# Right halves of V made late, w1 reloaded in halves, accumulations of tile 0 moved, maxima negated in the reduction and token sums on TensorE

## The edit

Right halves of V are made later for 8 blocks of seq 0 (5, 7, 9, 11 to 15) and 9 of seq 1 (1, 3, 4, 5, 7, 9, 10, 11, 13). They stand at named places: before and after the landmark matmuls, and between the steps of the third stage; block 1's and 3's of seq 1 stand at the end of the loop before. Those inside the third stage are copied out of PSUM by VectorE, the others by ScalarE. The first load that overwrites Wv's slot waits for the last of them. The sums over 32 tokens of seq 1 are made on TensorE by matmuls with a 128x4 selector, as those of seq 0 already were, and VectorE copies 32 columns of the result; before, VectorE reduced the whole transposed block. Maxima are negated by the reduction itself, the quantization scale takes two steps less, and in the loop the softmax steps stand between the norm steps. The first half of w1's reload waits for half of its slot to be read only. The accumulations of x and bo into tile 0's output are issued around seq 1's landmark matmuls, all eight before the third stage; before, they were issued one by one along the third stage. Casts and transposes of weights in the first stage stand one or two blocks earlier.

The diff, cut to its core:

```diff
 N_SP1 = 8
-PLAIN = {2: (4,), 5: (5,), 8: (6,), 9: (7,), 10: (8,), 11: (9,), 12: (10,), 13: (11,)}
-CAST = {7: 8, 10: 10, 13: 12, 14: 14, 15: 16, 16: 18, 17: 20, 18: 22}
-WKT0 = {15: (0,), 16: (1, 2), 17: (3, 4), 18: (5, 6, 7)}
+PLAIN = {1: (4,), 4: (5,), 6: (6,), 8: (7,), 9: (8,), 10: (9,), 11: (10,), 12: (11,)}
+CAST = {6: 8, 9: 10, 11: 12, 13: 14, 14: 16, 15: 18, 16: 20, 17: 22}
+WKT0 = {14: (0,), 15: (1,), 16: (2, 3), 17: (4, 5), 18: (6, 7)}
 NXT = 6
...
 N_MAX0 = 11
-BO0 = [(0,), (1,), (2, 3)]
 LATE = 10
...
            13: ("at_st1", 9), 14: ("at_l14", 1), 15: ("at_l15", 1)}
+V_LATE = [{"lm": (5, 2), "a3": (7, 3), (0, 3): (9, 5), (0, 4): (11, 7),
+           (1, 0): (12, 5), (1, 3): (13, 6), (2, 0): (14, 6), (4, 0): (15, 6)},
+          {"in": (1, 0), "tail": (3, 5), "lm": (4, 2), (0, 3): (5, 5), (0, 4): (7, 7),
+           (1, 0): (9, 5), (1, 3): (10, 6), (2, 0): (11, 6), (4, 0): (13, 6)}]
+V_LATE_B = [[b for b, bank in late.values()] for late in V_LATE]
 A1_STEPS = [(6, 2), (6, 3), (7, 0), (7, 1), (7, 2)]
...
+
+def v_units():
+
+    out = []
+    for s in range(NSEQ):
+        for b in range(NB):
+            for h in range(2):
+                if h == 0 or b not in V_LATE_B[s]:
+                    n = len(out)
+                    out.append((s, b, h, 7 if s else n % 4))
+                if s and (b, h) == (NB - 2, 0):
+                    out.append((s, V_LATE[s]["in"][0], 1, V_LATE[s]["in"][1]))
+            if s and b == NB - 2:
+                out.append((s, V_LATE[s]["tail"][0], 1, V_LATE[s]["tail"][1]))
+        for pos, (b, bank) in V_LATE[s].items():
+            if pos not in ("in", "tail"):
+                out.append((s, b, 1, bank))
+    return out
+
+
+V_UNITS = v_units()
+V_INDEX = {u[:3]: n for n, u in enumerate(V_UNITS)}
+
+
+def v_late(s, pos):
+
+    return V_INDEX[s, V_LATE[s][pos][0], 1] + 1
+
+
+V_ALL = [v_late(s, (4, 0)) for s in range(NSEQ)]
+V_ACT = [v_late(0, "a3"), v_late(1, "lm")]
+
+
+def v_last_on(bank, n):
+
+    return max([m + 1 for m in range(n) if V_UNITS[m][3] == bank], default=0)
...
             sp.wait_ge(S["xq_st%d" % i], 16 * NB)
+        for i in range(2):
+            sp.wait_ge(S["wt_st%d" % i], 16 * N_SP1 // 2)
+        sp.wait_ge(S["a1_ps"], 3 * NPAIR)
+        self.sp_w1(sp, 0)
         sp.wait_ge(S["o_ps"], NSEQ * NPAIR)
         self.sp_xq(sp, 0)
+        sp.wait_ge(S["a1_ps"], 4 * NPAIR)
+        self.sp_w1(sp, 1)
+        sp.wait_ge(S["zt_ps"], 2)
         self.sp_invbc(sp, 0)
-        sp.wait_ge(S["zt_ps"], 2)
-        sp.wait_ge(S["a1_ps"], 4 * NPAIR)
-        for i in range(2):
-            sp.wait_ge(S["wt_st%d" % i], 16 * N_SP1 // 2)
-        for i in range(2):
-            sp.dma_start(out=self.slot[1][:, i * 4096:(i + 1) * 4096],
-                         in_=self.w1_sp[:, i * 4096:(i + 1) * 4096]
-                         ).then_inc(S["w1_ld"], 16)
         for k in (NPC, NPC + 1):
...
-    def pe_xl(self, pe, b):
-
-        S = self.S
-        pe.wait_ge(S["ln_z"], b + 1)
+    def pe_xl(self, pe, s, b):
+
+        S = self.S
+        g = s * NB + b
+        pe.wait_ge(S["ln_z"], g + 1)
+        if s:
+            pe.wait_ge(S["xl"], NB + b)
+            if b >= 2:
+                pe.wait_ge(S["v_ev"], self.v_done(b - 2))
         for kc in range(KC):
-            ins = pe.matmul(self.pb[7][:, kc * M + 4 * b:kc * M + 4 * b + 4],
-                            self.z2[b % 2][:, kc * 128:(kc + 1) * 128], self.sel,
+            c = 4 * kc if s else kc * M + 4 * b
+            ins = pe.matmul(self.pb[7][:, c:c + 4],
+                            self.z2[g % 2][:, kc * 128:(kc + 1) * 128], self.sel,
                             start=True, stop=True)
-        ins.then_inc(S["xl"], 1)
+        if s == 0:
+            ins.then_inc(S["xl"], 1)
+
+    def v_done(self, b):
+
+        return V_INDEX[1, b, 0 if b in V_LATE_B[1] else 1] + 1
...
         S = self.S
-        g = s * NB + b
-        n = 2 * g + half
+        n = V_INDEX[s, b, half]
+        bank = V_UNITS[n][3]
         if half == 0:
...
             pe.wait_ge(S["wv_cd"], 1)
-            pe.wait_ge(S["ln_ex"], g + 1)
-        if s:
-            bank = 7
-            pe.wait_ge(S["v_ev"], n)
-        else:
-            bank = n % 4
-            if n >= 4:
-                pe.wait_ge(S["v_ev"], n - 3)
+            pe.wait_ge(S["ln_ex"], s * NB + b + 1)
+            if s:
+                pe.wait_ge(S["xl"], NB + min(b + 2, NB))
+        if v_last_on(bank, n):
+            pe.wait_ge(S["v_ev"], v_last_on(bank, n))
         for kc in range(KC):
...
+    def pe_v_late(self, pe, s, pos):
+        S = self.S
+        if pos in V_LATE[s]:
+            if pos == "in":
+                pe.wait_ge(S["l_exp"], 2 * NB)
+            elif pos == "tail":
+                pe.wait_ge(S["ln_ex"], 2 * NB)
+            elif pos == "lm" and s:
+                pe.wait_ge(S["l_cp"], NB)
+            elif pos == (1, 3):
+                pe.wait_ge(S["kbd"], 2 * (s + 1))
+                pe.wait_ge(S["iv_cp"], s + 1)
+            elif pos == (4, 0):
+                pe.wait_ge(S["p_nx"], s * ITERS + 3)
+            self.pe_v(pe, s, V_LATE[s][pos][0], 1)
+
...
             if ln:
+                self.pe_xl(pe, 1, i - 1)
                 self.pe_ln_x(pe, 1, i - 1)
...
                 self.pe_v(pe, 1, i - 2, 0)
+            if i == NB:
+                self.pe_v_late(pe, 1, "in")
             if ln:
...
                 self.pe_s1_tp(pe, 0, i - 1)
-            if i >= 2:
+            if i >= 2 and i - 2 not in V_LATE_B[1]:
                 self.pe_v(pe, 1, i - 2, 1)
...
                 self.pe_wkt(pe, 1, pr, pr % 2)
+                if pr == 1:
+                    self.pe_v_late(pe, 1, "tail")
...
         own.wait(k)
-        k = own.inc(ve.tensor_scalar(self.clip, self.amax, 1e-5, None, ALU.max))
+        k = own.inc(ve.tensor_scalar(self.invsx[:, b:b + 1], self.amax, 1e-5,
+                                     1.0 / 127.0, ALU.max, ALU.mult))
         if n < NB:
...
         own.wait(k)
-        k = own.inc(ve.reciprocal(self.rcl, self.clip))
+        own.inc(ve.reciprocal(self.sx, self.invsx[:, b:b + 1]))
         if n < NB:
...
                        ).then_inc(S["ln_mv"], 1)
-        own.wait(k)
-        own.inc(ve.tensor_scalar(self.sx, self.rcl, 127.0, None, ALU.mult))
-        ve.tensor_scalar(self.invsx[:, b:b + 1], self.clip, 1.0 / 127.0,
-                         None, ALU.mult)
         own.wait()
...
     def dve_norm(self, ve, s, b):
...
+            own.wait(self.dve_amax(ve, s, b))
+            own.wait(self.dve_invsx(ve, s, b))
+            own.inc(ve.reciprocal(self.sx, self.invsx_of(s, b)))
...
+    def dve_norm_softmax(self, ve, b, i):
+        S, own = self.S, self.dv
+        if b >= NB or i >= NB:
+            self.dve_norm(ve, 1, b)
+            if i < NB:
+                self.dve_softmax(ve, 0, i)
+            return
+        p1 = self.p1[i % 2].rearrange("p (h m) -> p h m", m=M)
+        ka = self.dve_amax(ve, 1, b)
+        ve.wait_ge(S["l_exp"], 2 * i + 2)
+        ks = own.inc(ve.reduce_sum(self.ssum, p1, axis=AX.X))
+        own.wait(ka)
+        ka = self.dve_invsx(ve, 1, b)
+        own.wait(ks)
+        ks = own.inc(ve.reciprocal(self.srec, self.ssum))
+        own.wait(ka)
+        ka = own.inc(ve.reciprocal(self.sx, self.invsx_of(1, b)))
+        own.wait(ks)
+        ve.tensor_tensor(p1, p1, self.srec[:, :, None].broadcast_to(
+            [128, 16, M]), ALU.mult).then_inc(S["l_sm"], 1)
+        own.wait(ka)
+        ve.wait_ge(S["l_sm"], i + 1)
...
-    def dve_xl(self, ve, s, bb):
-        S = self.S
-        if bb >= 0:
-            g = s * NB + bb
-            ve.wait_ge(S["ln_ex"], g + 1)
-            src = self.xnT[:, bb * D:(bb + 1) * D].rearrange(
-                "p (kc n w) -> p kc n w", kc=KC, w=GRP)
+    def dve_xl(self, ve, b):
+
+        S = self.S
+        if b < NB:
+            ve.wait_ge(S["ln_tx"], NB + b + 1)
             dst = self.xl.rearrange("p (kc n) -> p kc n", kc=KC)[
-                :, :, bb * 4:bb * 4 + 4]
-            ve.reduce_sum(dst, src, axis=AX.X).then_inc(S["xl"], 1)
+                :, :, b * 4:b * 4 + 4]
+            ve.tensor_copy(dst, self.pb[7][:, 0:4 * KC].rearrange(
+                "p (kc n) -> p kc n", kc=KC)).then_inc(S["xl"], 1)
...
             ve.wait_ge(S["s2_ps"], s + 1)
-            own.inc(ve.reduce_max(self.s2m, v3(pb[4]), axis=AX.X))
-            own.wait()
-            ve.tensor_scalar(self.s2nm, self.s2m, -1.0, None, ALU.mult
-                             ).then_inc(S["s2_nm"], 1)
+            ve.reduce_max(self.s2nm, v3(pb[4]), axis=AX.X, negate=True
+                          ).then_inc(S["s2_nm"], 1)
         elif step == (1, 0):
...
                     own.wait()
-                    own.inc(ve.reduce_max(self.mx3, self.mx4, axis=AX.X))
-                    own.wait()
                     if g:
                         ve.wait_ge(S["p3_exp"], 4 * g)
-                    ve.tensor_scalar(self.nmax3, self.mx3, -1.0, None, ALU.mult
```

(120 more changed lines are left out.)

## The computation

```python
def moore_penrose_pinv(x, num_iter):        # 64 x 64 per head, 6 iterations
    z = swapaxes(x, -1, -2) / (col * row)
    for _ in range(num_iter):
        xz = x @ z
        z = 0.25 * z @ (13.0 * I - xz @ (15.0 * I - xz @ (7.0 * I - xz)))
    return z

# x: (16, 2048, 1024) f32; 16 heads of 64, M = 64 landmarks of 32 tokens each
xn = layernorm(x)
k, q, v = split_heads(xn @ Wk), split_heads(xn @ Wq) / 8, split_heads(xn @ Wv)
q_l, k_l = mean of q, k over each group of 32 tokens
s1 = softmax(q @ k_l.T); s2 = softmax(q_l @ k_l.T); s3 = softmax(q_l @ k.T)
attn = (s1 @ (pinv(s2, 6) @ (s3 @ v))) @ Wo + bo

# FFN: rows quantized to int8 steps, weights to -1, 0, 1 (scale mean |w|)
h = bit_linear(xn, w1)                      # w1: (4096, 1024)
h = silu(depthwise_conv1d(h, conv_w, conv_b))   # 3 taps over the tokens
out = x + attn + bit_linear(h, w2)          # w2: (1024, 4096)
```

## Where the time went without the edit

| | |
|---|---|
| median of 3 runs | 1679.62 us (1678.37 to 1721.72) |
| profiled execution | 1682.98 us; its slowest core spans 1681.4 us |
| TensorE (PE) busy | 1551.1 us, 92% |
| VectorE (DVE) busy | 1312.8 us, 78% |
| ScalarE (ACT) busy | 1137.0 us, 68% |
| GpSimd (POOL) busy | 278.2 us, 17% |
| V of 32 blocks, L713 | 119.9 us of TensorE |
| FFN matmuls, L1193 and L1203 | 482.7 and 478.5 us of TensorE |

### One profiled run, no edit

How to read it: one execution, slowest core, us unless ns; L and a number is a source line. 1 busy time by engine, 2 the same in 40 slices (tenths; PEclk the granted TensorE clock), 3 DMA queues, 4 the chain that set the end, 5 groups by cost and what they waited for, 6 DMA issues and landing times.

```text
span 1681.4 us, 30363 instructions; the slowest of 8 cores (1667.4 to 1681.4 us)
## 1 busy us (share of the span) xinstructions
PE 1551.1 (92%) x9847; PEld 779.7 (46%) x9900; DVE 1312.8 (78%) x1927; ACT 1137.0 (68%) x1641; POOL 278.2 (17%) x294
## 2 busy tenths in 40 slices
PE   4888978999987878988899999999999999999998
PEld 2564653444445544444444444444444444444443
DVE  7955667888656566888789899898898988988970
ACT  4755456777645564877777677776877777768761
POOL 4542311112104302222001101011001010110001
PEclk9999999999999999999999999999999999999999
DMA  8974663899538785444635606436156064461513
GB/s 239 220 201 141 192 196 125 266 250 253 149 117 219 206 159 175 161 139 151 203 80 76 106 14 95 75 49 97 38 76 107 14 96 75 54 97 34 75 26 51
DMA packets 67914, 214.13 MB, mean 127 GB/s; under 512 B 7696, under 2 KB 14256, under 8 KB 61616
## 3 DMA queue, kind: packets, MB, share of 16 engines
q0 software_dynamic: 25920, 73.41, 28.2%
q1 hardware_dynamic: 41840, 138.78, 26.4%
HBM read 168.11 MB, written 86.00 MB: 151 GB/s over the span
## 4 chain that ended last, share of the span: by engine, by line
PE 75%; DVE 9%; issue 5%; DMA 5%; ACT 4%; DVEq 0%; POOL 0%; ACTq 0%; SPq 0%; POOLq 0%
PE pp L1203 26%; PE pp L1193 24%; PE pp L1015 5%; PE pp L713 4%; PE pp L918 4%; PE pp L979 4%; DMA wr<-w1T 2%; DMA xq_sp<-rs 1%; DVE rs L1664 1%; DMA wr<-w_sp 1%; PE pp L838 1%; DVE cell L1660 1%; DMA ag<-Wk 1%; PE pp L995 1%; PE pp L844 1%
## 5 line engine op out<-in xcount | busy, mean ns | idle before, releaser
L1193 PE MATMUL pp<-rs,wr 128*128 128x512 bf16 x2048 | 482.7, 380 | 9.4 <-DMA wr<-w_sp 6.0
L1203 PE MATMUL pp<-wr,ag 128*128 128x512 fp8e4 x2048 | 478.5, 380 | 4.6 <-ACT ag L2185 4.6
L1193 PEld LDWEIGHTS pp<-rs,wr 128*128 128x128 fp8e4 x2048 | 200.6, 98 | 254.7 <-issue 17.3
L1203 PEld LDWEIGHTS pp<-wr,ag 128*128 128x128 bf16 x2048 | 200.5, 98 | 247.1 <-issue 8.5
L2252 ACT ACTIVATE rs<-rs,cb_sb,cw_sb 128x512 f32<-128x512 f32 x256 | 194.6, 807 | 78.6 <-DVE rs L1765 77.8
L1765 DVE TENSOR_TENSOR rs<-pp,rs 128x1024 f32<-128x1024 f32 x128 | 156.5, 1222 | 57.2 <-PE pp L1193 56.2
L2376 POOL DMA_DIRECT2D out<-rs x64 | 55.7, 1003 | 760.3 <-ACT rs L2206 753.2
L1723 DVE SCALAR_TENSOR_TENSOR rs<-rs,cw_sb 128x512 f32<-128x512 f32 x256 | 179.9, 744 | 1.7 <-ACT rs L2252 1.4
L2218 ACT ACTIVATE hx<-rs 128x512 f32<-128x512 f32 x224 | 139.4, 629 | 47.4 <-DVE rs L1736 44.1
L1841 DVE TENSOR_TENSOR rs<-hx,pp 128x1024 int16<-128x1024 f32 x128 | 145.7, 1212 | 16.0 <-PE pp L1160 14.8
L1736 DVE SCALAR_TENSOR_TENSOR rs<-rs,cw_sb 128x512 f32<-128x512 f32 x224 | 157.6, 744 | 0.0
(11 more groups left out here) (197 smaller groups left out, 1932.0 us busy)
## 6 DMA issues: line engine op xcount, KB each, us to landing
wr<-w1T SPq DMA_DIRECT2D x32, 1024.0 KB, 6.8
wr<-w2T SPq DMA_DIRECT2D x18, 1024.0 KB, 7.3
rs<-x SPq DMA_DIRECT2D x32, 512.0 KB, 7.8
out<-rs POOLq DMA_DIRECT2D x64, 256.0 KB, 5.6
wr<-w2T POOLq DMA_DIRECT2D x14, 1024.0 KB, 6.2
out<-x POOLq DMA_DIRECT2D x7, 2048.0 KB, 16.5
out<-bo POOLq DMA_DIRECT2D x7, 2048.0 KB, 23.6
out<-rs SPq DMA_DIRECT2D x18, 512.0 KB, 5.2
```

The lines of the kernel that those rows point to most:

```text
L1193: ins = pe.matmul(self.pb[bank], self.w1f[:, kc * DH + hc * 128: kc * DH + hc * 128 + 128], xq[:, kc], start=(kc == 0), stop=(kc == KC - 1))
L1203: return pe.matmul(self.pb[bank], self.h2q[:, hc * TT + tb * 128:hc * TT + tb * 128 + 128], self.w2_of(hc, half), start=(hc == 0), stop=(h ...
```

## Measured

New time over old: 1.0081, so slower.

The changed kernel takes 1696.19 us (median of 4 runs, 1694.24 to 1697.13) against 1682.21 us (median of 4) for the kernel before: ratio 1.0081, 95% interval 1.0062 to 1.0101. It is slower by 0.8%, some 14 us, where 20 us less were forecast. All ratios here leave disturbed executions out, which the medians and ranges of single kernels can hold.

What follows compares the result with a forecast made beforehand. Four engines set the pace in turns: TensorE, VectorE and DMA in the first stage, TensorE alone in the loop, while TensorE waits in the third stages. Terms: -8 - 10 + 9 - 6 - 3 - 2 = -20 us, to 1660 us (1647 to 1676).

Steps and rivals of the forecast that it cites:

- TensorE alone sets the loop of seq 0's logits and seq 1's layer norm, so 15.6 us less of V and 5.4 us more of token sums make it 10 us shorter: Loop: TensorE busy 39.44 of 40 us; 9 halves leave, 16 token sums come in, VectorE and ScalarE have room: 10 us gained.
- Seq 0's first stage gives 8 of the 13.8 us: First layer-norm stage: 8 right halves of 1.73 us leave, 13.8 us, of which 8 us are counted as gained.
- the discount: Seq 0's first stage: only 8 of 13.8 us counted, since DMA and VectorE nearly fill that stage as well.
- A third of the 29.4 us does not fit into the holes of the third stages, 9 us lost: Landmark and third-softmax stages: 29.4 us fit about two thirds; short holes and VectorE's copies of V lose 9 us.
- Moving tile 0's sums away gives 3 us: Seq 1's stretch: moving tile 0's sums from the late weight loads gains 3 us of a 4.5 us wait.
- w1 in halves gives 6 us: Before the FFN: the w1 halves start earlier, gaining 6 us; TensorE waited 6.0 us there for w1's reload.
- The rest of the kernel, forecast unchanged: The FFN: claimed to be untouched by the change and to keep its length.
- Negations and scale chain give 2 us: Softmax and quantization steps: fused negations and a shorter scale chain gain 2 us.
- The estimate of 5.4 us for them: Loop: 16 token sums of seq 1 come onto TensorE at 0.34 us each at most, 5.4 us.
- The rival named: First stage held by DMA and VectorE, third stages longer by 29.4 us against 21 gained: near 1688 us; no separate chance.

## Review

### Why the prediction was wrong

The forecast was 1660 us (1647 to 1676); the measured time is 1696.19 us, 0.8% above the kernel before. The main cause is that right halves of V were taken out of stages that did not get shorter for it, and put into stages that got longer: with all of them put back the ratio fell from 1.0081 to 1.0001. In the loop of seq 0's logits that is because a right half covered a copy of ScalarE's that TensorE now waits for. The second is that the early accumulations into tile 0 delayed the small stores of ternary w1; with them put back alone it fell to 1.0028, and with both put back to 0.9940, so that without early accumulations the late halves cost 1.0028 - 0.9940 = 0.9%. What remained of the change was a gain of 0.6%, 10 us.

- "TensorE alone sets the loop of seq 0's logits and seq 1's layer norm, so 15.6 us less of V and 5.4 us more of token sums make it 10 us shorter": this step failed, by 19 us. The loop became 8.6 us longer (212.2 to 220.8), 6.3 us of it by the late halves, since it took 214.5 us with seq 1's back. Not all nine halves leave it: two of them stand at its end, so 7 x 1.73 = 12.1 us leave and not 15.6. And a busy share of 39.44 us of 40 shows that TensorE had no idle time; it doesn't show that it would have none with less work. The right half stood between the softmax transposes and the attention matmul and covered ScalarE's copy between the two, which is queued behind another copy of 1.02 us. Without it TensorE waits about 2 us, 21.5 us in 11 waits, against some 4 us in two before. That ScalarE's order was the reason is shown: with its needed copy first, and all halves still late, the loop took 204.2 us, 16.6 us less, and the kernel 0.9985; the same swap with seq 1's halves back gained 5.3 us only.

  Part of the loss is TensorE's clock. After such waits the attention's 16 matmuls took 5.30 us in some blocks instead of 3.61, and on core 1 two of six windows of 20 us in the loop show a granted clock of 0.91 where before showed 1.00: part of them ran at the lower of TensorE's two levels, 1.2 GHz instead of 2.4. Between 285 and 455 us this happened up to three times on a core, 3 x 1.69 = 5.1 us. The granted clock of that stretch was 0.97 on six cores and 0.99 and 1.00 on the other two, against 1.00 on every core but one (0.99) in the kernel before, and 1.00 on all with seq 1's halves back or with the needed copy first. The Trainium skill (TensorE: Matmul & The Clock Gate, "What's actually happening") says that the lower level is the default and that activity lifts it. By that, idle pauses can cost more than their own length; the trace agrees.
- "Seq 0's first stage gives 8 of the 13.8 us": too much, it gave 1.9 us. VectorE paced it at 4.86 us a block (41.24 to 46.10) in the kernel before and at about 4.60 after, with two steps of the scale chain gone. Near its end, on the slowest core, TensorE waited 3.3 us for a copy of ScalarE's that stood behind one waiting for a store of quantized rows, with the DMA share at 0.94 to 0.96, and the granted clock was 0.80 in 80 to 100 us, where it was 1.00 before. Both limits stood in the window of the kernel before (VectorE busy 42.62 us of 50, DMA share 0.94); the discount was too small.
- "A third of the 29.4 us does not fit into the holes of the third stages, 9 us lost": too low. Measured are 7 to 9 us in seq 0 and, with the accumulations where they had been, 6.5 us in seq 1, together 14 to 16 us. The mechanism holds, the size was short: 15 halves came into these stages, 26.0 us, since two stay at the loop's end, and more than half of that did not fit.
- "Moving tile 0's sums away gives 3 us": this step failed in sign. It cost 13.0 us in seq 1's third stage without late halves and 7.7 us with them. Their gain was taken from a wait of 4.5 us for a late VectorE copy near their old place, which only the slowest core had (0.8 us or less on the other seven), and their cost at the new place was not asked for, where the ternary stores and loads form a chain in which every store holds the next load. One of these stores took 17.41 us, from issue to landing.
- "w1 in halves gives 6 us": right. The wait of 6.0 us for its reload is gone and the stretch is 5.5 us shorter. The rest of the kernel, forecast unchanged, became 6.1 us shorter; of it about 2.4 us are the first FFN matmuls, 3.57 and 2.58 us long after the old wait and 1.89 us each now. The other 4 us were not traced.
- "Negations and scale chain give 2 us" can't be separated by these runs. With all V and the accumulations back, the token sums included, the loop is 2.5 us longer than before (214.7 against 212.2), while VectorE is relieved in it. The 16 token sums hold up the following transposes by about 0.2 us each, 3.3 us (for instance from 410.93, a sum's start, to 411.13, that of the transposes). The estimate of 5.4 us for them was high.
- The rival named, that the third stages grow by the full 29.4 us and the first stage stays, ends at 1688 us. It had the right side, and the first stage nearly stayed. But the third stages lost some 14 to 16 us by the halves and not 29.4, and it counted 10 us gained in the loop and 3 us by moving tile 0's sums, where 8.6 and 7.7 us were lost: errors that partly cancel.

### What to carry to other kernels

Before moving work away from an engine that is nearly always busy, ask what that work covers: look at which two instructions it stands between, and whether the second waits for something that another engine makes out of the result of the first. If so, first shorten that answer (here by a swap of two copies in ScalarE's order, which gained 16.6 us with the work moved and 5.3 us without), then move the work. For background DMAs, price the stretch that they move into, above all small stores that a later load waits for.

### What the runs showed of the hardware

Accumulating DMAs occupied the DMA engines 7.8 us for a MB, against 3.4 us for a MB of the other queue in the same stretch, and beside them a store of 256 KB took 17.41 us from issue to landing (14.9 and 14.8 us at most on cores 3 and 5); in the matching stretch of the kernel before, four such stores took 2.5 us in the median. In the changed kernel's landmark matmuls, during the same accumulations, TensorE paused 4.3 us with no releaser in the trace (7.6 and 4.0 us on cores 3 and 5, 2.9 to 7.6 us on all eight). With the accumulations back it paused 0.2, 1.0 and 1.3 us at that line on the same cores, so they have to do with it. With the accumulations early and all halves of V back, that pause is not there, and 0.6 to 2.8 us stand in the matmuls right behind; through what they come about was not shown.

In the loop, idle waits of 1.9 to 2.2 us before the attention matmuls, in 9 of the 16 blocks, went with a granted clock of 0.97 on six of eight cores between 285 and 455 us: behind some of the waits 16 matmuls of 128x512 took 5.30 us instead of 3.61. With the waits cut to about 1 us by the other order of copies it was 1.00 on all eight cores. Behind which of the waits the clock falls was not shown.
